# A two-layer graph network on one core: ranks of the last two regions computed in the layer before, blocks read evenly, first sums and feature load moved

## The edit

Four things: the ranks of the last two regions (48 groups) are computed in layer zero's last two chunks and stored in `place_f`; the blocks are spread over the last iteration too in the last two regions; the first half of chunk zero is added during the second half of the lookups of chunk one; the features are loaded in the block that prepares the edge columns, in two parts.

```diff
-SEGMENTS = ((0, 0, 0), (1, 0, 7), (2, 1, 9), (3, 2, 17), (4, 3, 25))
+SEGMENTS = ((0, 0, 0, 0), (1, 0, 7, 14), (2, 1, 9, 11), (3, 2, 14, 7), (4, 3, 20, 5))
+HALF = CG // 2
+AT_ONCE = 3
+NJ = SA[AT_ONCE]
+EARLY_RANKS = [2] * CG + [1] * 8 + [2] * (CG - 8)
...
-                act.dma_start(x_sb[:, 0:NB - 1, :], ...).then_inc(s_x, 16)      # first block
+                act.dma_start(x_sb[:, 0:X_FIRST, :], ...).then_inc(s_x, 16)     # block of the edge columns
+                act.dma_start(x_sb[:, X_FIRST:whole, :], ...).then_inc(s_xrest, 16)
...
                 norm_vector(dve, 0, rows(0), t, s, None, lambda: norm_sums(dve, 1, rows(1), t, s))
+                dve.wait_ge(s_xrest, 33)
...
                 chunk(look=0)
-                chunk(norm=0, look=1)
-                with dve.Fori(0, NCH - 2) as c:
-                    chunk(add=c, norm=c + 1, look=c + 2)
+                steps([(None, s) for s in range(HALF)], norm=0, look=1, soft_at=EARLY_SOFTMAX_AT)
+                steps([(s, s + HALF) for s in range(HALF)], add=0, look=1)
+                steps([(s if s >= HALF else None, s) for s in range(CG)], add=0, norm=1, look=2)
+                with dve.Fori(0, NCH - 3) as c:
+                    chunk(add=c + 1, norm=c + 2, look=c + 3)
...
+                def mark_early(e):
+                    if e > 1:
+                        dve.wait_ge(s_pk[0], NCH * CG + (e - 1))
+                    cols = slice((NJ + e) * GT, (NJ + e + 1) * GT)
+                    dve.tensor_tensor(early_hot[e % 2], iota_b.unsqueeze(1).broadcast_to([P, GT, NB]),
+                                      bins[:, cols].unsqueeze(2).broadcast_to([P, GT, NB]),
+                                      ALU.is_equal).then_inc(s_oh, 1)
+
+                def rank_early(e):
+                    cols = slice((NJ + e) * GT, (NJ + e + 1) * GT)
+                    dve.wait_ge(s_pk[0], NCH * CG + (e + 1))
+                    dve.wait_ge(s_sel[0], NCH * CG + (e + 1))
+                    first(dve.tensor_tensor(early_ranked, early_hot[e % 2],
+                                            ps_pick[0][:, 0, 0:NB].unsqueeze(1).broadcast_to([P, GT, NB]), ALU.mult))
+                    total = dve.tensor_tensor(early_total, early_total, ps_pick[0][0:1, 1, 0:NB], ALU.add)
...
+                    first(dve.tensor_reduce(early_rank, early_ranked, X, ALU.add))
+                    first(dve.tensor_tensor(place_f[:, cols], place_f[:, cols], early_rank, ALU.add))
+
+                def ranks_early(n):
+                    for e in range(sum(EARLY_RANKS[:n]), sum(EARLY_RANKS[:n + 1])):
+                        if e + 1 < NSG - NJ:
+                            mark_early(e + 1)
+                        rank_early(e)
...
-                chunk(add=NCH - 2, norm=NCH - 1)
-                chunk(add=NCH - 1, between=count_alike)
+                chunk(add=NCH - 2, norm=NCH - 1, between=ranks_early)
+                chunk(add=NCH - 1, between=rank_and_count)
...
+                def count_early(e):
+                    pe.wait_ge(s_oh, NCH * CG + (e + 3))
+                    pe.wait_ge(s_sel[0], NCH * CG + (e + 1))
+                    pe.matmul(ps_pick[0][:, 0, 0:NB], con[0:1, C_ONES:C_ONES + P], early_total, start=True, stop=False)
+                    for j in range(GT):
+                        pe.matmul(ps_pick[0][:, 0, 0:NB], below_b, early_hot[e % 2][:, j, :], start=False,
+                                  stop=(j == GT - 1))
+                    for j in range(GT):
+                        mm = pe.matmul(ps_pick[0][0:1, 1, 0:NB], ones_b[:, 0:1], early_hot[e % 2][:, j, :],
+                                       start=(j == 0), stop=(j == GT - 1))
+                    mm.then_inc(s_pk[0], 1)
...
                 def rank_group(turn, first, i):
+                    if r < AT_ONCE:
...
+                    else:
+                        dve.tensor_scalar(rank, place_f[:, cols], done_f[:, r:r + 1], None,
+                                          ALU.subtract).then_inc(s_slot, 1)
...
-                                    mark(turn, SA[p] + q + 1, i)
-                                for n in () if last else parts(per, QV)[q]:
+                                    if p < AT_ONCE:
+                                        mark(turn, SA[p] + q + 1, i)
+                                for n in () if last and i >= its else parts(per, QV)[q]:
                                     own_masks(turn, p, i, n)
...
-                                if not (last and q == QV - 1):
+                                if p < AT_ONCE and not (last and q == QV - 1):
                                     count_group(turn, SA[p] + q + 1, i)
```

More of the change, by code:

```diff
@@ L39 @@
 NC = NB // CB
+X_FIRST = 4 * CB
 CT = 112
@@ L46 @@
 QUESTION_AT = {0: 2, 1: 3, 6: 4, 7: 5, 8: 6}
+HALF = CG // 2
+EARLY_SOFTMAX_AT = (0, 1, 3, 4, 5)
+EARLY_QUESTION_AT = {0: 2, 1: 3, 4: 4, 5: 5, 6: 6}
 EXPONENTIALS_AT = 3
@@ L190, in build @@
         s_x = sem("x_loaded")
-        s_xz = sem("x_padding_zeroed")
+        s_xrest = sem("x_padding_zeroed_and_rest_of_x_loaded")
         s_zero = sem("zeros_written")
@@ L255, in _ @@
                 sp.wait_ge(s_copied, 96)
[L257 to L263, removed]
             @block.vector
             def _(dve):
-                dve.memset(x_sb[:, NB - 1, :], 0.0).then_inc(s_xz, 1)
+                dve.memset(x_sb[:, NB - 1, :], 0.0).then_inc(s_xrest, 1)
                 dve.memset(no_weight[:], 0.0).then_inc(s_zt, 1)
@@ L452, in _ @@
                 sp.wait_ge(s_los, 64)
+            @block.scalar
+            def _(act):
+                whole = NB - 1
+                act.dma_start(x_sb[:, 0:X_FIRST, :],
+                              x[0:X_FIRST * P, :].rearrange("(b p) f -> p b f", p=P)).then_inc(s_x, 16)
+                act.dma_start(x_sb[:, X_FIRST:whole, :],
+                              x[X_FIRST * P:whole * P, :].rearrange("(b p) f -> p b f", p=P)).then_inc(s_xrest, 16)
+                act.dma_start(x_sb[0:N - whole * P, whole, :], x[whole * P:N, :]).then_inc(s_xrest, 16)
             @block.vector
@@ L713, in build @@
         factor = sb(st, "factor", [P, 1])
+        early_hot = [onehot[b][0][:, 0:GT * NB].rearrange("p (j b) -> p j b", b=NB) for b in range(2)]
+        early_ranked = picked[:, 0:GT, :]
+        early_total = picked[0:1, GT, :]
+        early_rank = picked[:, GT + 1, 0:GT]
         ps_pick = [ps(st, f"ps_pick{b}", [P, 4, P]) for b in range(4)]
@@ L995, in softmax, with steps @@
                     yield
-                def chunk(add=None, norm=None, look=None, between=None):
-                    if look is not None:
+                def steps(todo, add=None, norm=None, look=None, soft_at=SOFTMAX_AT, between=None):
+                    if look is not None and todo[0][1] == 0:
                         make_onehots(look, 0)
@@ L1005, in chunk @@
                         next(soft)
-                    for s in range(CG):
+                    for n, (a, s) in enumerate(todo):
                         if look is not None:
@@ L1020, in chunk @@
                         next(soft)
+                def chunk(**of):
+                    steps([(s, s) for s in range(CG)], **of)
                 chunk(look=0)
-                chunk(norm=0, look=1)
-                with dve.Fori(0, NCH - 2) as c:
-                    chunk(add=c, norm=c + 1, look=c + 2)
+                steps([(None, s) for s in range(HALF)], norm=0, look=1, soft_at=EARLY_SOFTMAX_AT)
[3 more added lines that the diff above has]
+                    chunk(add=c + 1, norm=c + 2, look=c + 3)
                 bins_g = bins[:, :].rearrange("p (g j) -> p g j", j=GT)
@@ L1029, in count_alike @@
                 def count_alike(s):
-                    if s == 0:
-                        first(dve.memset(place_f[:], 0.0))
-                    elif s < GT:
+                    if 0 < s < GT:
                         first(dve.tensor_tensor(alike[:, :, 0:GT - s], bins_g[:, :, s:GT], bins_g[:, :, 0:GT - s],
@@ new lines, in rank_early @@
+                def rank_early(e):
[5 more added lines that the diff above has]
+                    total = dve.tensor_tensor(early_total, early_total, ps_pick[0][0:1, 1, 0:NB], ALU.add)
+                    ends = NJ + e + 1 in SA
+                    if ends:
+                        k = SA.index(NJ + e + 1) - 1 - AT_ONCE
+                        first(total)
+                        first(dve.tensor_reduce(known[:, k:k + 1], early_total, X, ALU.max))
+                        dve.memset(early_total, 0.0).then_inc(s_sel[0], 1)
+                    else:
+                        total.then_inc(s_sel[0], 1)
+                    first(dve.tensor_reduce(early_rank, early_ranked, X, ALU.add))
+                    first(dve.tensor_tensor(place_f[:, cols], place_f[:, cols], early_rank, ALU.add))
@@ new lines, in ranks_early, with rank_and_count @@
+                def ranks_early(n):
[3 more added lines that the diff above has]
+                        rank_early(e)
```

(101 more changed lines are left out.)

61 lines of the change are left out of this document (28 added, 33 removed).

## The program it belongs to

```python
edge_index = jnp.stack([src, dst])               # sorted by dst
h = jnp.maximum(_layernorm(x), 0.0)
# layer zero
h0 = h @ W; e_src = h0 @ a_src; e_dst = h0 @ a_dst
raw = leaky_relu(e_src[src] + e_dst[dst], 0.2)
exp = jnp.exp(raw - segment_max(raw, dst)[dst])
alpha = exp / segment_sum(exp, dst)[dst]
x = x + elu(segment_sum(h0[src] * alpha[:, None], dst) + bias)
h = jnp.maximum(_layernorm(x), 0.0)
# layer one: sums go to row = src, the unsorted end
a = edge_weight * (jnp.concatenate([h[src], h[dst]], -1) @ weight)
out = segment_sum(a, src) / jnp.maximum(segment_sum(1, src), 1)[:, None]
x = x + out + bias
```

## Baseline

| what | value |
|---|---|
| time, median of 3 runs | 4923.43 us (4916.83 to 4927.55) |
| profiled execution: its own time, its span | 4930.43 us, 4928.4 us |
| busy: POOL, DVE, PE, ACT | 3243.3, 2975.6, 2842.7, 1779.3 us |
| granted TensorE clock, mean | 0.759 |
| layer zero's gathers (L777) | 1568, 0.963 us each |
| layer one's scatters (L1873) | 1568, 1.042 us each |
| DVE busy from 2000 to 2100 us, POOL busy there | 11.55 us, 75.66 us |

### Its profile

The page is one execution under the profiler, slowest core; times in us unless marked ns, Lnnn a source line. Parts: engine busy times, 40 slices in busy tenths (PEclk is TensorE's granted clock), DMA queues, the critical chain, the costliest instruction groups (busy, mean ns, idle before and its releaser), DMA issues. The chain is left out here.

```text
span 4928.4 us, 106548 instructions
## 1 busy us (share of the span) xinstructions
PE 2842.7 (58%) x24446; PEld 2644.0 (54%) x24446; DVE 2975.6 (60%) x11923; ACT 1779.3 (36%) x5352; POOL 3243.3 (66%) x3185
## 2 busy tenths in 40 slices
PE   2556665556555655332465466665677756766655
PEld 1446665556555555331354365654566756655545
DVE  4798886656665656117555366665566746655546
ACT  1207776656666656563222122222122211111101
POOL 0357777777777777773577777777777765664422
PEclk8778888777777777565666678887788878877876
DMA  5355554444444443223466588886555545544434
GB/s 151 102 142 137 138 140 126 123 122 113 123 122 123 123 118 109 53 52 94 149 204 196 173 242 258 259 246 199 150 167 164 170 120 171 164 121 125 121 116 125
DMA packets 460777, 721.16 MB, mean 146 GB/s; under 512 B 77911, under 2 KB 223827, under 8 KB 460334
## 3 DMA queue, kind: packets, MB, share of 16 engines
q1 hardware_dynamic: 284940, 358.49, 27.5%
q0 software_dynamic: 100480, 208.40, 15.2%
q10 hardware_dynamic: 74962, 149.74, 9.0%
HBM read 439.76 MB, written 278.98 MB: 146 GB/s over the span
## 5 line engine op out<-in xcount | busy, mean ns | idle before, releaser
L1873 POOL DMA_INDIRECT slots<-val,hi_src x1568 | 1634.1, 1042 | 701.2 <-issue 493.6
L777 POOL DMA_INDIRECT gath<-h_table,stage x1568 | 1510.2, 963 | 520.4 <-issue 476.5
L1823 ACT ACTIVATE val<-ps_val,w_lo 128x128 f32<-128x128 f32 x1568 | 431.6, 380 | 1669.0 <-PE ps_val L1735 1355.7
L1141 PE MATMUL ps_w<-spread,gath 128*128 128x128 f32 x3136 | 611.3, 375 | 573.6 <-DMA gath<-h_table,stage 352.4
L1141 PEld LDWEIGHTS ps_w<-spread,gath 128*128 128x128 f32 x3136 | 571.1, 281 | 596.8 <-issue 595.6
L1127 PE MATMUL ps_pick<-tab,onehot 128*128 128x98 bf16 x9408 | 562.1, 227 | 151.6 <-DVE picked L824 122.3
L1080 ACT ACTIVATE spread<-spread,alpha,neg_alpha 128x128 f32<-128x128 f32 x1568 | 624.4, 480 | 25.3
L1127 PEld LDWEIGHTS ps_pick<-tab,onehot 128*128 128x128 bf16 x9408 | 530.7, 110 | 177.8 <-issue 170.9
L1743 PE MATMUL ps_rank<-so_far,con 1*128 1x98 f32 x392 | 109.8, 369 | 758.3 <-DVE bin_hot L1573 757.9
L1074 ACT ACTIVATE spread<-con,shifted 128x128 f32<-128x128 f32 x1568 | 479.4, 388 | 69.9 <-PE ps_w L1141 41.5
L1743 PEld LDWEIGHTS ps_rank<-so_far,con 1*128 1x128 f32 x392 | 75.2, 238 | 792.1 <-issue 792.1
(11 more groups left out here) (285 smaller groups left out, 3719.5 us busy)
## 6 DMA issues: line engine op xcount, KB each, us to landing
lo_rows<-lo_src_flat SPq DMA_DIRECT2D x196, 256.0 KB
lo_rows<-lo_dst_flat SPq DMA_DIRECT2D x196, 256.0 KB
drow<-dst_flat SPq DMA_DIRECT2D x196, 256.0 KB
slots<-zero_rows ACTq DMA_DIRECT2D x40, 1048.0 KB
back<-slots SPq DMA_DIRECT2D x99, 393.0 KB
slots<-zero_rows ACTq DMA_DIRECT2D x45, 786.0 KB
back<-slots SPq DMA_DIRECT2D x102, 327.5 KB
slots<-zero_rows ACTq DMA_DIRECT2D x13, 2096.0 KB, 9.7
```

The costliest lines, as they stand in the source:

```text
L777: pool.indirect_dma_start(gath[:, s, j, :], None, h_table, bass.IndirectOffsetOnAxis(ap=stage[s][:, j:j + 1], axis=0)).then_inc(s_gath[s], 16)
L1141: mm = pe.matmul(ps_w[q][:, 0:W], gath[:, s % RING, j, :], spread[:, q * GT + j, :], start=(j == 0), stop=(j == GT - 1))
L1823: cp = act.activation(val[:, slot, 0:D], ps_val[q][h][:, j, :], ACT.Copy, scale=w_lo[:, bass.ds((first + i * QV) * GT + h * HG + j, 1), 0])
L1873: pool.indirect_dma_start(slots[p], bass.IndirectOffsetOnAxis(ap=idx[q][:, tile:tile + 1], axis=0), val[:, q * GT + tile, :], None).then_i ...
```

## Measured

The edit saved 3.9% of the run time.

The changed kernel takes 4729.62 us (median of 4 runs, 4725.19 to 4735.79) against 4920.13 us for the kernel before: ratio 0.9612, 95% interval 0.9594 to 0.963. The profiled execution's span is 4730.9 us against 4928.4 us, 197.5 us shorter; the medians lie 190.5 us apart, as the profiled executions lie 10 us (before) and 3 us (after) above them. Where the 197.5 us lie is read from the starts of GpSimd's gathers and scatters; the numbers of groups give which scatter opens a region. The four scatters of zeros ahead of the first group are counted as well, so each boundary between regions lies four scatters, about 5 us, early, in every kernel alike. That puts about 5 us too much into the last region; what two kernels differ by changes by at most 0.2 us for the last two regions together, and by at most 4 us for one of them.

What follows compares the result with a forecast made beforehand. VectorE's long chain of masks, ranks and block sums was taken to bound layer one's last two regions, GpSimd setting the pace earlier. 145 + 18 + 12 - 8 = 167 us gave 4756 us, range 4695 to 4830.

Steps and rivals of the forecast that it cites:

- main term: Layer one's last two regions: taking the ranks out of 48 groups gives 149 us together, taken as 145.
- the start terms: Start and layer zero: first sums about 30 us sooner, counted as 18 us; feature load moved behind edge copies, 12 us.
- the price in layer zero: Layer zero's last two chunks: two ranks of about 3.7 us fit a step; only the last pair adds some 8 us.
- 3.3 us a group: Layer one's last two regions: VectorE's marking, multiplying, reducing (0.98, 0.97, 0.97 us) plus waiting for TensorE's counts, 10.3 us in 28 groups.
- 83 and 66 us: Gains in the regions of 28 and 20 groups; the first cut from 92 us by 224 scatters at 1.37 us.
- the even reading of blocks: Layer one's last two regions: keeps the blocks' number, mostly lets both regions go at one pace; no gain of its own.
- The earlier first sums: Chunk zero's first sums come about 30 us sooner, but its second half waits for chunk two's middle: 18 us back.
- The later feature load: At the start, edge copies end sooner, but the load then overlaps the columns' transfers and the normalisation: 12 us.
- The strongest way to slower: Ranks take 8 us, layer zero's two chunks grow by 110 us, last regions gain only 90 us: 4940 us; slower 0.03.

## Review

### Why the prediction held, and which terms were off

The prediction said 4756 us (4695 to 4830); 4729.62 us were measured. Direction and main term held; two terms were mis-sized, one too low by 34 us and one too low a cost by 19 us. That the total missed by only 27 us is in part luck: in the profiled executions the two regions gave 41 us more than was counted, the start terms together 5 and three regions of layer one 4 us more, while the price in layer zero was 19 us higher.

The main cause of the gain lies in layer one's last two regions. There GpSimd, which scatters at about 1.37 us an operation wherever it is fed, had been waiting for slot indices, because VectorE marked, multiplied and reduced for every group between its masks and block sums: that wait was 92.8 us before and 3.0 us after. The two regions took 724.3 us together and take 538.4 us, 186 of the 197.5 us by which the profiled execution is shorter. With the ranks computed early and the old spread of blocks they take 573.0 us: 151 us come with the ranks. The prediction's 3.3 us a group, held to GpSimd's pace in the first region, made 83 and 66 us, 149 in all. Measured with the ranks alone moved: 77.2 and 74.1 us. With VectorE's three operations run again and their results thrown away, 81.6 us were lost again; with TensorE's products run again, none (-5.0 us). So most of it was VectorE's time. With the ranks back in layer one 121.9 us were lost, and TensorE stood 202.7 us in front of its counts; the 40 us beyond VectorE's three operations go to the running sum of the counts and to the exchange of marks and counts, in shares that no run shows. That 149 us came so near is therefore in part luck: the prediction put the three operations at 2.92 us of its 3.3 us a group, 140 us in 48 groups, and they cost 81.6 us when they came back alone, since part of them fitted into idle time; what it counted at 0.37 us a group was worth more.

Nor did the ranks by themselves hold GpSimd. Before the change the last iteration of four groups in either region had ranks but no blocks, and it took 41.6 and 41.8 us, as after. Ranks and 25 blocks together made iterations of 70 us in the second region, 25 blocks without ranks 52 us, 20 blocks without ranks 42 us. A rival, that VectorE's marks lengthen GpSimd's scatters themselves, accounts for little here: 11 scatters of the two regions began inside a mark before and took 1.34 us on average against a median of 0.97, 4 us in all; with VectorE's operations run again there were 22 such, 9 of the 81.6 us.

The step that failed is the one that gave the even reading of blocks nothing ("keeps their number and mostly serves to let both regions run at one pace"). It is worth 34.5 us beside early ranks (573.0 to 538.4 us) and 63.9 us without them (724.3 to 660.4 us). Before, 25 blocks in each iteration but the last stood in TensorE's queue ahead of the fetches of values, while the last iteration had none; GpSimd's wait for values was 75.6 us before, 55.3 us with the old spread put back and 20.9 us with the even one. The number of blocks was the wrong thing to count: the iterations with 25 blocks took 52 us and the one without any 41 us, which is GpSimd's own pace, so time lost in a dense iteration is not given back in an empty one. Whether TensorE's sums or the VectorE work that they wait for made the dense iterations late, no run isolates.

The price of the ranks in layer zero was mis-sized: 8 us for the last pair, and nothing for the others, since VectorE was nearly idle and GpSimd issues eight gathers in 10 us. The way from the last gather to the first scatter did grow by 6.3 us, close to the 8, and VectorE's time did fit. But a mark makes the gather beside it longer, 1.29 us on average against 0.945, and GpSimd was the engine that set the pace: the last two chunks lost 20.6 us, 27 us in all. With the marks' second input moved to PSUM, for which one copy was added, the gathers went back to 1.01 us and the two chunks from 301.6 to 283.7 us.

The two terms at the start came out near in sum, and no run isolates either. The earlier first sums were to give 18 us, and chunks 0 to 11 became 26.5 us shorter. Of this 19.6 us are the gaps that were meant, one of 36.9 us that became one of 1.9 and one of 15.4 us, the second, as forecast, where the ring waits for the second half of chunk zero; the other 7 us lie in gathers that are a little shorter, unexplained. The later feature load was to give 12 us, and the first gather came 8.6 us sooner: the edge copies start 23 us sooner, and the column loads beside the features give 15 of that back.

In sum, 151 + 34 + 26 + 9 - 27 us and 4 us in the earlier regions make the 197 us of the profiled executions. The strongest way to slower, ranks of 8 us that hold layer zero up by 110 us, did not come; the cost was 27 us and of another kind. Its 4940 us also leaves out the 30 us forecast for the start; with them its own terms make about 4913 us.

### What to carry to other kernels

Find the engine that issues without a break and ask, for each stage where it falls behind, which operand it waits for: here indices and values were late for two separate reasons, and each part of the change removed one. Work moved under an idle engine's time is free only if it leaves the pacing engine alone; look at the duration of that engine's single instruction, not only at busy shares. Blocks that several engines pass on in order are worth spreading evenly even when their number stays, if the densest iteration outlasts the pacing engine: here 25 blocks in an iteration did, 17 and 20 did not.

### What the runs showed of the hardware

A VectorE operation with two inputs in SBUF held up GpSimd's indirect gathers: 1.70 us beside a mark against 0.94 to 0.95 us beside an operation of the same length with one input in PSUM, and 1.29 against 1.01 us on average once the mark's own input was moved. The Trainium skill, "SBUF — State Buffer", section "Who interferes with whom", says that a VectorE instruction with two SBUF inputs contends with a GpSimd instruction that reads SBUF. By that rule the gather, whose indices lie there, waits for the mark, and the trace agrees, with about 0.75 us added to a gather that starts just behind one. It is a wait and not a slower gather: of the 39 gathers that began inside a mark in the changed kernel, the 36 that began 0.09 to 0.84 us into it all ended 0.82 us after the mark did, and the three that began within 0.04 us of its start took 0.94 to 0.95 us. With the mark's input in PSUM, 32 gathers began inside one and took 0.946 us on average. Layer one's scatters do the same: with VectorE's operations run again in the last two regions, the 17 that began 0.06 to 0.79 us into a mark ended 0.84 us after it. In the changed kernel 46 scatters of the first three regions still begin inside a mark and take 1.28 us on average against a median of 0.97; by estimate that is 14 us, and no run tried to win them.

TensorE's 17 products for each of the last 48 groups, put back without their waits, cost layer one's last two regions nothing that shows: 310.7 us against 316.1 and 222.8 against 222.3.
